# Two of ten on-chip tables gathered from memory instead of picked by matmul, in the last two pairs of a DLRM tower

### Which function is being tuned?

```python
e = jnp.stack([tbl_0[ids[:, 0]], tbl_1[ids[:, 1]], ..., tbl_25[ids[:, 25]]], axis=1)
combined = jnp.concatenate([dense[:, None, :], e], axis=1)      # 2048 x 27 x 128
z = jnp.einsum('bfd,bgd->bfg', combined, combined)[:, iu, ju]   # upper triangle, 351
h = jnp.concatenate([z, dense], axis=1)                         # 2048 x 479
h = jnp.maximum(h @ W_top1 + b_top1, 0.0)                       # 512
h = jnp.maximum(h @ W_top2 + b_top2, 0.0)                       # 256
y = h @ W_top3                                                  # 2048 x 1
```

### What does the change do?

In pairs 6 and 7, the first two of the ten tables are not picked but gathered: 8 picks and 18 gathers for each tile, 36 for each pair, where there were 10 picks and 32 gathers. The two tables' gathers come last in each tile. The 18 vectors make five groups a tile (4, 4, 4, 3, 3) where 16 made four, so a pair has ten turns, one in each slot of the phase. Slots 3 and 7 have no pick. The waits that named the last pick of tables 0 and 1 name the one that is now the last, in pair 5. The loads of ids and tables are as before.

```diff
+SPARED = {6: 2, 7: 2}
...
 def picks_of(v):
-    return list(range(OH, OH + extras(v))) + list(range(OH)) if v else list(range(OH + extras(v)))
+    return list(range(OH, OH + extras(v))) + list(range(SPARED.get(v, 0), OH)) if v else list(range(OH + extras(v)))
 def groups_of(v):
-    n = NX - 1 - extras(v)
+    n = NX - 1 - extras(v) + SPARED.get(v, 0)
...
     between = [[] for _ in range(OH)]
+    places = SOON_TURNS if last else SLOTS
+    if len(turns) > len(places):
+        places = range(len(turns))
+    for k in range(len(turns)):
+        between[places[k]].append(turns[k])
     for k in range(STEPS):
-        between[SOON_TURNS[k] if last else SLOTS[k]].append(turns[k])
         between[SOON_DOTS[k] if last else SLOTS[k]].append(("dots", u, k))
...
-    for pick, other in zip(picks, between):
-        works += [pick] + other
+    without = [3, 7][:OH - len(picks)]
+    for n, other in enumerate(between):
+        if n not in without:
+            works.append(picks.pop(0))
+        works += other
     return works
...
+    others = [t for t in range(NT) if t not in [f for f, _ in gathered]]
+    gathered = gathered + list(zip(others, picked))[:max(SPARED.values())]
...
+    last_of_first_tables = max(n for n, work in enumerate(inflow) if work[0] == "pick" and work[2] < 2)
...
# three waits: loads of zt of pair 6 (SyncE, VectorE) and of the last tile (GpSimd)
-                    sp.wait_ge(tp_ready, place["pick", NP - 1, 1] + 1)
+                    sp.wait_ge(tp_ready, last_of_first_tables + 1)
```

More of the change, by code:

```diff
@@ L379, in _ @@
             t = TILES - 1
-            pool.wait_ge(tp_ready, place["pick", NP - 1, 1] + 1)
+            pool.wait_ge(tp_ready, last_of_first_tables + 1)
             pool.wait_ge(z_stored[t % 2], (t // 2 + 1) * 16 * S)
@@ L666, in split_zt @@
                 if u >= NP - 2:
-                    dve.wait_ge(tp_ready, place["pick", NP - 1, 1] + 1)
+                    dve.wait_ge(tp_ready, last_of_first_tables + 1)
                 elif u:
```

### What does the profiler show before the change?

The page is one execution under the profiler, slowest core; times in us unless marked ns, Lnnn a source line. Parts: engine busy times, 40 slices in busy tenths (PEclk is TensorE's granted clock), DMA queues, the critical chain, the costliest instruction groups (busy, mean ns, idle before and its releaser), DMA issues.

```text
span 379.4 us, 13779 instructions
## 1 busy us (share of the span) xinstructions
PE 340.6 (90%) x5960; PEld 309.3 (82%) x5960; DVE 259.0 (68%) x767; ACT 145.1 (38%) x259; POOL 241.5 (64%) x258
## 2 busy tenths in 40 slices
PE   0657678998899999999999999999999999999996
PEld 0556567987798998898889998899889988898984
DVE  2799998787879367945878468945785577933320
ACT  2344534334433344423433344333433334324322
POOL 3777777777777777777677777776777777200010
DMA  8999734363626245532636254623544264303500
GB/s 225 292 265 265 186 120 109 102 163 87 156 78 161 74 137 112 139 77 70 166 80 155 76 147 97 160 70 107 134 103 125 69 172 91 70 2 61 88 27 0
DMA packets 67541, 45.71 MB, mean 120 GB/s; under 512 B 52031, under 2 KB 59215, under 8 KB 67482
## 3 DMA queue, kind: packets, MB, share of 16 engines
q1 hardware_dynamic: 54156, 16.05, 20.0%
q0 software_dynamic: 8016, 16.33, 16.7%
q10 hardware_dynamic: 5310, 12.45, 10.2%
HBM read 39.05 MB, written 5.76 MB: 118 GB/s over the span
## 4 chain that ended last, share of the span: by engine, by line
PE 78%; DVE 12%; issue 5%; ACT 2%; DMA 2%; ACTq 0%; DVEq 0%
PE ps_t L400 38%; PE ps_m L460 12%; PE ps_g L439 12%; DVE onehot L628 10%; PE ps_m L473 7%; PE ps_t L414 5%; DMA ids_b<-in_ids_rows 2%; PE ps_g L434 2%; PE ps_m L481 1%; ACT xt L530 1%; DVE table_lo L636 1%; ACT w_hi L571 0%; DVE zt_lo L684 0%; DVE zt_hi L679 0%; ACT table_hi L514 0%
## 5 line engine op out<-in xcount | busy, mean ns | idle before, releaser
L375 POOL DMA_INDIRECT x<-in_tbl,idx x248 | 239.5, 966 | 84.5 <-issue 70.4
L628 DVE TENSOR_SCALAR onehot<-ids_b,row_id 125x256 fp32r<-125x256 int32 x640 | 198.7, 381 | 87.5 <-PE ps_t L400 81.7
L400 PE MATMUL ps_t<-onehot,table_lo 125*128 125x256 f32 x640 | 165.4, 296 | 28.0 <-DVE onehot L628 13.9
L400 PE MATMUL ps_t<-onehot,table_hi 125*128 125x256 f32 x640 | 156.1, 282 | 0.6 <-issue 0.6
L400 PEld LDWEIGHTS ps_t<-onehot,table_lo 125*128 125x128 f32 x640 | 121.3, 190 | 39.7 <-issue 19.2
L400 PEld LDWEIGHTS ps_t<-onehot,table_hi 125*128 125x128 f32 x640 | 121.7, 190 | 0.1
L530 ACT COPY xt<-ps_t 128x256 f32<-128x256 f32 x84 | 57.1, 680 | 140.9 <-PE ps_t L400 138.6
L439 PE MATMUL ps_g<-xt 128*27 128x27 f32 x3584 | 52.6, 193 | 3.8 <-issue 1.5
L439 PEld LDWEIGHTS ps_g<-xt 128*27 128x27 f32 x3584 | 41.9, 104 | 16.6 <-issue 14.6
L541 ACT COPY xt<-ps_t 128x512 f32<-128x512 f32 (+1 forms) x64 | 46.7, 730 | 0.0
L414 PE MATMUL ps_t<-ident,x 128*128 128x128 f32 x248 | 37.6, 272 | 0.0
(11 more groups left out here) (50 smaller groups left out, 213.4 us busy)
## 6 DMA issues: line engine op xcount, KB each, us to landing
ids_b<-in_ids_rows ACTq DMA_DIRECT2D x16, 640.0 KB
arrived<-in_tbl SPq DMA_DIRECT2D x12, 448.0 KB
z_scratch<-zs SPq DMA_DIRECT2D x56, 87.8 KB
x<-in_tbl,idx POOLq DMA_INDIRECT x248
arrived<-z_scratch SPq DMA_DIRECT2D x32, 58.5 KB
dn<-in_dense_cols ACTq DMA_DIRECT2D x8, 128.0 KB, 2.2
arrived<-z_scratch SPq DMA_DIRECT2D x15, 52.0 KB
arrived<-in_w_pairs SPq DMA_DIRECT2D x1, 702.0 KB
```

The source lines that it names most:

```text
L375: pool.indirect_dma_start(x[:, n % XR, i, :], None, table, bass.IndirectOffsetOnAxis(ap=idx[:, v * TPP + tl, f:f + 1], axis=0))\
L400: mm = nc.tensor.matmul(ps_t[:, n % 2, 0:CW], tables[k][part][:, c * D:(c + 1) * D], onehot[0:VP, c, :], start=(c == 0 and part == 1), sto ...
L628: last = nc.vector.tensor_scalar(onehot[0:VP, c, :], ids_k, row_id[0:VP, c:c + 1], None, ALU.is_equal)
```

### What were the times without the change?

| | before |
|---|---|
| time, median of 3 runs | 380.68 us (379.69 to 380.78) |
| the profiled execution, its time | 381.26 us |
| the profiled execution, its span | 379.4 us |
| PE (TensorE matmul) busy | 340.6 us, 90% |
| DVE (VectorE) busy | 259.0 us, 68% |
| POOL (GpSimd) busy | 241.5 us, 64% |
| ACT (ScalarE) busy | 145.1 us, 38% |
| share of PE in the chain that ended last | 78% |
| share of the pick's matmuls (L400) in it | 38% |
| granted clock of TensorE | 1.0 |

### Did it help?

The edit saved 1.3% of the run time.

The changed kernel took 375.04 us (median of 4 runs, 374.57 to 376.68) where the kernel before took 380.44 us (median of 4, 379.69 to 380.78). The ratio is 0.9868, 95% interval 0.9835 to 0.9902, so 5.0 us less by the ratio, between 3.7 and 6.3 (the two medians differ by 5.4). The profiled execution took 374.57 us with a span of 372.8 us, against 381.26 and 379.4.

A forecast was written before the change was run, and what follows sets the result against it. TensorE sets the pace, with GpSimd's gathers a close second limit. TensorE's 7.0 us less, cut slightly by GpSimd, moves the last dots from 345.1 to 338.7: 380.7 - 6.4 = 374.3 us, range 372.3 to 377.0.

The forecast's parts named there:

- the price of a pick: Last two phases: each of four picks taken out saves TensorE 2.08 us on the chain of waits, 8.3 us together.
- 0.6 us for GpSimd: Last dots: TensorE alone would start them at 338.1 us; GpSimd's gathers cut the gain slightly, to 338.7.
- the waits of the added turns: Last two phases: four more, smaller turns were allowed 0.4 us of waits on TensorE.
- GpSimd's lead: Last gather ended at 325.5 us, last dots began at 345.13; 10 us more gathers end it at 335.5 or 1 sooner.
- the stall behind VectorE: Last phase, 323 to 329 us: TensorE stood about 6 us behind VectorE; 0 to 2 us of it may go.
- 8.3 - 0.9 = 7.4: TensorE in the last two phases: four picks save 8.3 us, eight added transposes cost 0.9 us.
- the 2.2 us that the prediction borrowed from another load: Before the last dots: the last gather's landing takes about 2.2 us, a figure from the dense load.
- the 1 us that shrinking waits for a free buffer were to give back: GpSimd's gathers: waits like the 1.27 us at 305.6 shrink, so the last gather ends about 1 us before 335.5.

### Why the prediction held, and the steps in it that did not

The prediction was 374.3 us; the kernel took 375.04 us. Its direction held, and so did its size within the range: it forecast 6.4 us less, and 5.0 were measured by the ratio to a kernel before at 380.44 us. Two terms of its sum did not hold (the price of a pick, and 0.6 us for GpSimd), a third is not settled (the waits of the added turns), and two readings beside the sum were wrong (GpSimd's lead and the stall behind VectorE).

**Main cause: four picks left TensorE's queue.** TensorE paces the last two phases: in the kernel before it was busy 95.4 of the 98.1 us from the first layer in phase 4, just ahead of the changed part, to the last dots. In the changed kernel this stretch took 92.6 us, 5.5 less. With only the four picks taken out, and nothing gathered in their place, the kernel took 0.9824 of the time before (0.9782 to 0.9865), 6.7 us less. With the gathers and turns as well it took 0.9868 (0.9835 to 0.9902), 5.0 us less. The difference, about 1.7 us, is what the gathers, transposes and turns together take back; the two intervals overlap, so this part is known only roughly.

**The pick was priced too high.** The prediction took 2.08 us a pick from the chain of waits, 8.3 us for four. The chain gives a pick the whole of its last matmul, 0.28 us, though matmuls start 0.117 us apart and the next work overlaps that end. When the pick goes, its neighbour pays for the end: in the changed kernel a turn of three transposes took 0.33 us behind a pick and 0.48 behind dots. That leaves 2.08 - 0.15 = 1.93 us a pick, 7.7 for four. TensorE's busy time from the first layer in phase 4 to the last dots fell by 6.4 us where the prediction's terms make 8.3 - 0.9 = 7.4. The pick's price explains 0.6 of this 1.0 us; the other 0.4 stays open. In the profile with only four picks out the busy time fell by 7.5 us once 1.5 us at the lower clock are set aside, an estimate of 1.9 us a pick. With eight picks taken out and nothing in their place the kernel took 0.9663 of the time before (0.9621 to 0.9704), 1.6 us a pick, but there 30% of the chain of waits ran through the gathers, so that run does not price a pick by itself. The Trainium skill, "Perfetto Trace Analysis", at its head under the title, warns that matmul busy time is a bad metric because matmuls are pipelined; the 0.28 us durations at a distance of 0.117 us agree. The Trainium skill, "TensorE: Matmul & The Clock Gate", "Wait — 56ns, not 53.3ns?", gives N / 2.4 GHz + 2.5 ns from start to start, by which an estimate for 256 columns is 109 ns; this trace has 117, and the measurement decides.

**Whether the waits of the added turns were priced too low is not settled.** The prediction allowed 0.4 us for four more turns. The kernel before with the same 32 gathers in ten turns a pair took 1.0036 (1.0006 to 1.0065), 1.4 us more, with TensorE's busy time unchanged and 1.7 us more of idle time. But 0.4 us is inside the interval, and the idle time over the same part was 4.5 us as well in the profile with only the four picks out, which adds no turns, and 5.1 in that of the changed kernel without its new gathers. In the changed kernel it rose by 0.9 us.

**GpSimd did not trim the gain, though its lead was used up.** The prediction let the last gather hold back the last dots by 0.6 us. In the changed kernel the last turn began at 336.95 us with no idle time before it. With the eight new gathers not issued the kernel was not faster (0.9903, 0.9870 to 0.9936, against 0.9868). With four more of them, 5.0 us of GpSimd, it was slower (0.9973, 0.9940 to 1.0007), by 4.0 us, and TensorE waited 4.7 us for gathers. In that run the gather in the chain landed 3.2 us after its start, 2.3 us behind the 0.94 of its instruction, near the 2.2 us that the prediction borrowed from another load. By this measure the changed kernel's last gather, started at 333.58, landed 0.1 to 0.2 us ahead of its turn, an estimate. The Trainium skill, "DMA: Bandwidth & Descriptors", "Anatomy of one DMA — SWDGE (gpsimd) path", gives a fixed cost of about 2.0 us, setup included, and bytes / 436 GB/s; for the 64 KB of a gather that makes an estimate of 2.15 us. The 2.3 us behind the instruction are near it, the 3.2 us from its start are not.

**GpSimd's end was hit partly by luck.** The prediction had the last gather end between 334.5 and 335.5 us, and it ended at 334.6. But the profiled execution of the changed kernel was 1.6 us ahead of that of the kernel before when the changed part began, and GpSimd with it. Counted from the first layer in phase 4, the last gather was forecast to end after 87.5 to 88.5 us, and it ended after 89.2: the gathers grew by 10.7 us, not by 9 to 10. The step that failed is the 1 us that shrinking waits for a free buffer were to give back: from there on the kernel before has two such waits, 1.29 and 1.27 us, and the changed kernel one of 2.57. Single gathers that took up to 1.57 us instead of 0.94 are in the rest.

**The stall behind VectorE was misread.** The prediction said that TensorE stood for about 6 us, 323 to 329 us, behind VectorE. The chain of waits does go through VectorE there, but TensorE was at work most of the while on what was ready (columns: stretch, length, busy us of PE, PEld, DVE, ACT, POOL, clock, DMA share, GB/s; the kernel before):

```profile
322.00:324.00 2.00, 2.00 (x19) 2.00 (x19) 0.91 (x4) 0.39 (x2) 1.64 (x2) 1.00 0.82 159
324.00:326.00 2.00, 2.00 (x76) 1.79 (x75) 2.00 (x7) 1.14 (x2) 1.21 (x2) 1.00 0.32 60
326.00:328.00 2.00, 2.00 (x67) 1.83 (x68) 2.00 (x6) 0.78 (x2) 0.00 (x0) 1.00 0.28 78
328.00:330.00 2.00, 1.31 (x40) 1.23 (x30) 1.88 (x8) 0.75 (x2) 0.00 (x0) 1.00 0.24 57
```

It idled 0.7 us. The prediction booked nothing for this relief, which was right for the sum: with the four spared one-hots still made, 32 compares of about 0.34 us more for VectorE, the kernel took 0.9839 (0.9806 to 0.9872), no slower.

**What the two profiles alone would have misled to.** The profiled spans differ by 6.6 us, almost the predicted 6.4. But 1.6 us of that lay ahead of every changed instruction, and in the changed part only 5.5 us were gained; the tail gave back 0.5. Tails of 34.1 to 34.9 us appear among kernels with the same work there, so the 0.5 us are not put down to the change. Together that is 5.0 us, as the ratio of the timed runs has it. That 375.04 lies so near to 374.3 is in part luck too: the 0.6 us booked for GpSimd, which cost nothing, stood against about as much booked too much for the four picks.

### What carries over to other kernels?

A stretch of the chain that goes through an engine does not say that the others stood; read their busy time over the same window before booking a stall. Price work taken out of a pipelined queue by its distance from start to start, not by its piece of the chain, and compare executions from a mark just ahead of the change. When work is moved from a full engine to one that runs ahead, the lead is what may be spent: here ten microseconds of gathers were free, and of the next five 4.7 showed as waits and 4.0 in the timed runs.

### What did the hardware show beyond expectation?

After a short gap of TensorE the granted clock fell in some executions and not in others. With four picks out, TensorE was busy 1.43 of 3 us while VectorE made the one-hot, and in the next 4 us the granted clock was 0.57; the matmuls stood 0.213 us apart instead of 0.117, so a pick took 1.5 us longer, on top of the 1.6 us gap. The Trainium skill, "TensorE: Matmul & The Clock Gate", "What's actually happening", has the same two levels, 1.2 and 2.4 GHz. In the changed kernel's profile such a fall came at 95 to 105 us (granted clock 0.84 and 0.82 in two stretches of 5 us), behind a wait of 1.56 us for a one-hot, far ahead of the change. The length of the wait alone does not decide it. The kernel before waited 1.65 us for a one-hot at the same place and kept its clock, as the same stretch shows (before, then after; the granted clock is the third column from the right):

```profile
95.00:100.00 5.00, 3.35 (x85) 2.95 (x84) 5.00 (x16) 1.72 (x4) 4.09 (x4) 1.00 0.59 186
95.00:100.00 5.00, 3.44 (x62) 3.19 (x49) 4.39 (x15) 1.19 (x3) 3.78 (x5) 0.84 0.55 176
```

With four more gathers TensorE waited 2.91 us before the last turn, and the granted clock stayed at 1.00 from 338 to 350 us. What decides it, these runs do not show.
